# Five layers over 16 sequences on one core: the last 64 gate and up columns in one stationary and four column tiles, and the last layer's weights queued behind the first gate weights

## What was changed

In the weights of F the last 64 gate columns and the last 64 up columns lie side by side, so that the last chunk's base takes one stationary of 128 columns in place of two of 64, and gate and up come out one below the other in the partitions. The last chunk's low-rank part is four matmuls on column tiles of 32 in place of two of 64 columns. ScalarE and VectorE move the last chunk's results with two instructions of 64 partitions in place of one. The loads of F's weights (13 in place of 9, and so F waits for 13) leave the late weights and are issued behind the first return of the gate weights; the third sequence's query and context blocks and the second sequence's rows are issued ahead of the gate weights' store. What the first block did with the constants on VectorE and ScalarE moves into the main block, behind the first transpose on VectorE and ahead of everything on ScalarE, with semaphores of its own; TensorE waits for the constants where it first reads them.

```diff
 HEAD_SP = """
-A0 lq | A0 lc | A1 lq | A0 lx | A1 lc | M0 ws | M0 wb | A2 lq | A1 lx | A2 lc | A3 lq | A2 lx | C0 lm | C1 lm | M1 ws
+A0 lq | A0 lc | A1 lq | A0 lx | A1 lc | A2 lq | A1 lx | M0 ws | M0 wb | A2 lc | A3 lq | A2 lx | C0 lm | C1 lm | M1 ws
...
+        def columns(f, m):
+
+            return m * (FC - 1) * P + f * P if f < FC - 1 else 2 * (FC - 1) * P
...
-                dve.wait_ge(w_c, 16 * 6)
-                nc.vector.tensor_copy(ident_b[:, :], ident)
-                nc.vector.tensor_copy(mask_b[:, :], mask[:, :])
-                nc.vector.tensor_scalar(bq0_eo[:, 0, :], bqk0[:, 0:KC], even, None, ALU.mult)
-                nc.vector.tensor_scalar(bq0_eo[:, 1, :], bqk0[:, 0:KC], odd, None, ALU.mult)
-                nc.vector.tensor_tensor(simsq[:, :, :], simn[:, :, :], simn[:, :, :], ALU.mult)
-                dve.wait_ge(pre_act, 1)
-                nc.vector.tensor_scalar(sig[:, :], sig[:, :], 1.0, None, ALU.add).then_inc(pre_dve, 1)
-                dve.wait_ge(pre_dve, 1)
-                nc.vector.reciprocal(sig[:, :], sig[:, :])
...
-                act.wait_ge(w_c, 16 * 6)
-                nc.scalar.activation(sig[:, :], sig[:, :], ACT.Exp, scale=-1.0).then_inc(pre_act, 1)
...
-                    load(wgu[:, :, :], f_gu.rearrange("(c p) n -> p c n", p=P), w_f)
+
+                def last_weights():
+                    def whole_last(dst, src):
+                        n = (FC - 1) * P
+                        src = src.rearrange("p (m n) -> p m n", m=2)
+                        load(dst[:, 0:2 * n].rearrange("p (m n) -> p m n", m=2), src[:, :, 0:n], w_f)
+                        load(dst[:, 2 * n:2 * DFF].rearrange("p (m n) -> p m n", m=2), src[:, :, n:DFF], w_f)
+
+                    for c in range(KC):
+                        whole_last(wgu[:, c, :], f_gu[c * P:(c + 1) * P, :])
                     load(wd[:, 0:FC - 1, :], f_d[0:(FC - 1) * P, :].rearrange("(c p) n -> p c n", p=P), w_f)
                     load(wd[0:ffc(FC - 1), FC - 1, :], f_d[(FC - 1) * P:DFF, :], w_f)
                     load(wr[:, :, :], f_r.rearrange("(c p) n -> p c n", p=P), w_f)
                     load(wa[:, :, :], f_a.rearrange("(c p) n -> p c n", p=P), w_f)
-                    load(wb[:, :], f_b, w_f)
+                    whole_last(wb[:, :], f_b)
                     load(wad[:, 0:FC - 1, :], f_ad[0:(FC - 1) * P, :].rearrange("(c p) n -> p c n", p=P), w_f)
                     load(wad[0:ffc(FC - 1), FC - 1, :], f_ad[(FC - 1) * P:DFF, :], w_f)
                     load(wbd[:, :], f_bd, w_f)
...
                         load(M.wbc[:, g, :], gate[G * g:G * g + G, :].rearrange("e t -> (e t)").unsqueeze(0).broadcast_to([P, BANK]), M.w_ld[g // 2])
+                    if M.turn == 0:
+                        last_weights()
...
                     if A.turn == 0:
+                        pe.wait_ge(w_c, 16 * 6)
                         for c in range(KC):
                             nc.tensor.transpose(b[:, D + c * P:D + (c + 1) * P], bv0[:, c * P:(c + 1) * P], ident)
...
                 def f_base(f):
...
                     b = opened(f"F b.{f}", F.base_sb, f + 1)
-                    w = ffc(f)
-                    for m in range(2):
+                    for m in range(1 if f == FC - 1 else 2):
+                        o = columns(f, m)
                         for c in range(KC):
-                            o = m * DFF + f * P
-                            mm = nc.tensor.matmul(b[0:w, m * P:(m + 1) * P], wgu[:, c, o:o + w], F.xT[:, c, :],
+                            mm = nc.tensor.matmul(b[:, m * P:(m + 1) * P], wgu[:, c, o:o + P], F.xT[:, c, :],
                                                   start=(c == 0), stop=(c == KC - 1))
                     mm.then_inc(F.base_ps, 1)
 
                 def f_lora(f):
                     pe.wait_ge(F.xam_sb, nth(F.xam_sb, 1))
                     b = opened(f"F l.{f}", F.lora_sb, f + 1)
-                    w = ffc(f)
-                    for m in range(2):
-                        o = m * DFF + f * P
-                        mm = nc.tensor.matmul(b[0:w, m * 2 * P:(m + 1) * 2 * P], wb[:, o:o + w], xam[:, m, :, :], start=True, stop=True)
+                    if f < FC - 1:
+                        for m in range(2):
+                            o = columns(f, m)
+                            mm = nc.tensor.matmul(b[:, m * 2 * P:(m + 1) * 2 * P], wb[:, o:o + P], xam[:, m, :, :], start=True, stop=True)
+                    else:
+                        for n in range(G):
+                            o = columns(f, 0) + 32 * n
+                            mm = nc.tensor.matmul(b[32 * n:32 * n + 32, 0:2 * P], wb[:, o:o + 32], xam[:, n // 2, :, :], start=True, stop=True,
+                                                  tile_position=(0, 32 * n), skip_group_check=True)
                     mm.then_inc(F.lora_ps, 1)
...
+                def gate_exp():
+                    act.wait_ge(w_c, 16 * 6)
+                    nc.scalar.activation(sig[:, :], sig[:, :], ACT.Exp, scale=-1.0).then_inc(gate_exp0, 1)
+
                 def a_q():
                     act.wait_ge(A.q_ps, nth(A.q_ps, 1))
-                    if A.turn:
+                    if A.turn == 0:
+                        act.wait_ge(const_sb, 1)
+                    else:
                         act.wait_ge(A.y_sb, nth(A.y_sb, 0))
...
-                    w = ffc(f)
-                    nc.scalar.activation(F.gu[0:w, :, f % GU, 0, :], bank(f"F b.{f}")[0:w, 0:2 * P].rearrange("p (m t) -> p m t", m=2),
-                                         ACT.Copy).then_inc(F.base_sb, 1)
+                    if f < FC - 1:
+                        a = nc.scalar.activation(F.gu[:, :, f % GU, 0, :], bank(f"F b.{f}")[:, 0:2 * P].rearrange("p (m t) -> p m t", m=2), ACT.Copy)
+                    else:
+                        w = ffc(f)
+                        for m in range(2):
+                            a = nc.scalar.activation(F.gu[0:w, m, f % GU, 0, :], bank(f"F b.{f}")[m * w:(m + 1) * w, 0:P], ACT.Copy)
+                    a.then_inc(F.base_sb, 1)
...
+                gate_exp()
...
+                def constants():
+                    dve.wait_ge(w_c, 16 * 6)
+                    nc.vector.tensor_scalar(bq0_eo[:, 0, :], bqk0[:, 0:KC], even, None, ALU.mult)
+                    nc.vector.tensor_scalar(bq0_eo[:, 1, :], bqk0[:, 0:KC], odd, None, ALU.mult).then_inc(const_sb, 1)
+                    nc.vector.tensor_copy(ident_b[:, :], ident)
+                    nc.vector.tensor_copy(mask_b[:, :], mask[:, :])
+                    nc.vector.tensor_tensor(simsq[:, :, :], simn[:, :, :], simn[:, :, :], ALU.mult).then_inc(const_sb, 1)
+                    dve.wait_ge(gate_exp0, 1)
+                    then(nc.vector.tensor_scalar(sig[:, :], sig[:, :], 1.0, None, ALU.add))
+                    then(nc.vector.reciprocal(sig[:, :], sig[:, :]))
+
                 def a_x0_turned():
                     if A.turn:
                         dve.wait_ge(A.score_ps, nth(A.score_ps, -G))
                     dve.wait_ge(A.xq_ld, nth(A.xq_ld, 16 * G))
                     nc.vector.transpose(flat(A.xT), A.xq[:, :]).then_inc(A.xT0_sb, 1)
+                    if A.turn == 0:
+                        constants()
...
                 def f_lora(f):
-                    w = ffc(f)
                     dve.wait_ge(F.base_sb, nth(F.base_sb, f + 1))
                     dve.wait_ge(F.lora_ps, nth(F.lora_ps, f + 1))
-                    nc.vector.tensor_tensor(F.gu[0:w, :, f % GU, 1:3, :], bank(f"F l.{f}")[0:w, :].rearrange("p (m s t) -> p m s t", m=2, s=2),
-                                            F.gu[0:w, :, f % GU, 0:1, :].broadcast_to([w, 2, 2, P]), ALU.add).then_inc(F.lora_sb, 1)
+                    if f < FC - 1:
+                        v = nc.vector.tensor_tensor(F.gu[:, :, f % GU, 1:3, :], bank(f"F l.{f}")[:, :].rearrange("p (m s t) -> p m s t", m=2, s=2),
+                                                    F.gu[:, :, f % GU, 0:1, :].broadcast_to([P, 2, 2, P]), ALU.add)
+                    else:
+                        w = ffc(f)
+                        for m in range(2):
+                            v = nc.vector.tensor_tensor(F.gu[0:w, m, f % GU, 1:3, :],
+                                                        bank(f"F l.{f}")[m * w:(m + 1) * w, 0:2 * P].rearrange("p (s t) -> p s t", s=2),
+                                                        F.gu[0:w, m, f % GU, 0:1, :].broadcast_to([w, 2, P]), ALU.add)
+                    v.then_inc(F.lora_sb, 1)
```

More of the change, by code:

```diff
@@ L275, in decoder @@
         alone_ps = sem("alone_ps")
-        pre_dve, pre_act = [sem(f"pre_{n}") for n in ("dve", "act")]
+        gate_exp0, const_sb = sem("gate_exp0"), sem("const_sb")
         bvT_sb, norm_sb, inverse_sb, simn_sb = [sem(n) for n in ("bvT_sb", "norm_sb", "inverse_sb", "simn_sb")]
@@ L674, in a_values0 @@
                     if A.turn == 0:
+                        pe.wait_ge(const_sb, 2)
                         for c in range(KC):
```

(2 more changed lines are left out.)

## The program it belongs to

```python
x = _layernorm(x + _L0_attn_ref(x, L0_attn_w_qkv, L0_attn_b_qkv, L0_attn_w_out, L0_attn_b_out), axis=-1)
x = _layernorm(x + _L0_xattn_ref(x, ctx_2048, ctx_2048), axis=-1)
x = _layernorm(x + _L0_ffn_ref(x, L0_ffn_sim_matrix, L0_ffn_gates, L0_ffn_q_proj, ...), axis=-1)
x = _layernorm(x + _L1_attn_ref(x, L1_attn_Wq, L1_attn_Wk, L1_attn_Wv, L1_attn_Wo), axis=-1)
x = _layernorm(x + _L1_xattn_ref(x, ctx_2048, ctx_2048, mask_BxS2_ff1, L1_xattn_Wq, ...), axis=-1)
x = _layernorm(x + _L1_ffn_ref(x, L1_ffn_Wg, L1_ffn_Wu, L1_ffn_Wd, L1_ffn_Wr, ...), axis=-1)
```

```python
gate_base = xf @ Wg.T
up_base = xf @ Wu.T
base_out = jax.nn.silu(gate_base) * up_base @ Wd.T
...
g_lora = xf @ Ag_e.T @ Bg_e.T * SCALING
u_lora = xf @ Au_e.T @ Bu_e.T * SCALING
h = jax.nn.silu(gate_base + g_lora) * (up_base + u_lora)
d_delta = h @ Ad_e.T @ Bd_e.T * SCALING
```

## Baseline

| | before |
|---|---|
| time, median of 3 runs | 1296.45 us (1296.32 to 1302.03) |
| the profiled execution, its own time and its span | 1299.34 us, span 1297.4 us |
| TensorE matmul (PE), busy | 1203.9 us, 93% |
| TensorE weight load (PEld), busy | 911.2 us, 70% |
| VectorE (DVE), busy | 992.9 us, 77% |
| ScalarE (ACT), busy | 675.8 us, 52% |
| GpSimd (POOL), busy | 459.8 us, 35% |
| PE's share of the chain that ended last | 73% |
| DMA over the span | 44.75 MB, mean 34 GB/s |
| granted TensorE clock, mean | 0.963 of full speed |

### One profiled run, no edit

One profiled execution on the slowest core, in us unless ns is written; L12 is line 12 of the kernel. 1 busy time (PEld: TensorE's weight loads), 2 busy tenths in 40 slices (PEclk: granted clock), 3 DMA queues, 4 the chain that ended last, 5 costly groups with the idle time before them and its releaser, 6 DMA issues.

```text
span 1297.4 us, 25580 instructions
## 1 busy us (share of the span) xinstructions
PE 1203.9 (93%) x9194; PEld 911.2 (70%) x9194; DVE 992.9 (77%) x2210; ACT 675.8 (52%) x2495; POOL 459.8 (35%) x581
## 2 busy tenths in 40 slices
PE   4577999999999999999999999999999999999967
PEld 3445687686868677786868677686867768676855
DVE  5445778788988878787997878888897777886443
ACT  3323448364655647364555747364655736454442
POOL 0133324334343434433343533433442442434312
PEclk8588899999999999999999999999999999999988
DMA  6830100010010101010010101010010101001000
GB/s 214 265 97 1 34 17 34 17 38 2 17 38 17 38 17 39 11 45 2 17 38 18 38 17 38 7 41 8 17 38 17 39 3 37 8 1 38 5 1 9
DMA packets 69758, 44.75 MB, mean 34 GB/s; under 512 B 47233, under 2 KB 59521, under 8 KB 69633
## 3 DMA queue, kind: packets, MB, share of 16 engines
q1 hardware_dynamic: 68640, 42.80, 11.4%
q10 hardware_dynamic: 992, 0.31, 0.1%
HBM read 40.87 MB, written 2.23 MB: 33 GB/s over the span
## 4 chain that ended last, share of the span: by engine, by line
PE 73%; DVE 12%; ACT 8%; issue 4%; POOL 1%; DMA 1%; SPq 0%; DVEq 0%; POOLq 0%; ACTq 0%
PE ps L724 23%; PE ps L590 7%; PE ps L596 6%; ACT a_probs L972 6%; PE ps L892 6%; PE ps L882 6%; PE ps L625 3%; PE ps L902 3%; DVE probsT L1228 3%; PE ps L606 3%; PE ps L905 3%; PE ps L581 3%; PE ps L752 2%; PE ps L782 2%; DVE b_xT L1372 2%
## 5 line engine op out<-in xcount | busy, mean ns | idle before, releaser
L724 PE MATMUL ps<-wmoe,m_wx 128*128 128x384 f32 x1024 | 346.2, 492 | 11.5 <-issue 8.3
L724 PEld LDWEIGHTS ps<-wmoe,m_wx 128*128 128x128 f32 x1024 | 192.5, 192 | 139.6 <-issue 18.1
L972 ACT ACTIVATE a_probs<-a_probs,a_nmax 128x128 f32<-128x128 f32 x512 | 197.7, 388 | 63.4 <-DVE a_nmax L1208 63.4
L1137 POOL TENSOR_TENSOR m_wx<-m_wbc,m_xT 128x512 f32<-128x512 f32 x128 | 162.4, 1274 | 187.0 <-PE ps L724 140.9
L1228 DVE STREAM_TRANSPOSE probsT<-a_probs 32x512 f32<-32x512 f32 x300 | 210.3, 701 | 8.4 <-ACT a_probs L972 4.2
L1159 POOL TENSOR_TENSOR f_gu<-f_gu 128x384 f32<-128x384 f32 x96 | 94.0, 1001 | 120.6 <-ACT f_gu L1056 120.1
L752 PE MATMUL ps<-wmo,m_wbc 128*128 128x256 f32 x512 | 118.7, 386 | 1.8 <-POOL m_wbc L1144 1.8
L752 PEld LDWEIGHTS ps<-wmo,m_wbc 128*128 128x128 f32 x512 | 97.0, 192 | 16.6 <-issue 2.0
L1228 DVE STREAM_TRANSPOSE probsT<-b_probs 32x512 f32<-32x512 f32 x150 | 104.9, 699 | 2.1
L1106 POOL TENSOR_TENSOR a_ve<-a_mv,eps 128x1 f32<-128x1 f32 x32 | 6.2, 194 | 275.8 <-DVE a_mv L1194 275.8
L1001 ACT ACTIVATE m_qkv<-ps 128x128 f32<-128x128 f32 x16 | 4.4, 277 | 187.5 <-PE ps L724 187.5
(11 more groups left out here) (246 smaller groups left out, 2207.6 us busy)
## 6 DMA issues: line engine op xcount, KB each, us to landing
m_wbc<-gate_weights SPq DMA_DIRECT2D x64, 256.0 KB, 3.8
wmoe<-in_moe_qkv SPq DMA_DIRECT2D x8, 768.0 KB, 10.6
a_xq<-in_x SPq DMA_DIRECT2D x64, 32.0 KB, 2.2
a_cq<-in_ctx SPq DMA_DIRECT2D x64, 32.0 KB, 2.2
a_xin<-in_x SPq DMA_DIRECT2D x16, 128.0 KB, 2.3
a_cx<-in_ctx SPq DMA_DIRECT2D x16, 128.0 KB, 2.0
wmo<-in_moe_o SPq DMA_DIRECT2D x1, 2048.0 KB, 21.1
out<-f_res SPq DMA_DIRECT2D x16, 128.0 KB, 4.1
```

What stands on the lines that cost most here:

```text
L724: mm = nc.tensor.matmul(b[:, 0:3 * H0], M.wx[:, n % RING, j * P:(j + 1) * P], wmoe[:, c, G * g + j, :], start=(n == 0 and j == 0), stop=(n ...
L972: a = nc.scalar.activation(p, p, ACT.Exp, bias=S.nmax[:, 4 * j + n:4 * j + n + 1], accum_out=S.rsum[:, h:h + 1])
L1137: nc.gpsimd.tensor_tensor(M.wx[:, n % RING, :].rearrange("p (j t) -> p j t", j=G), M.wbc[:, g, :].rearrange("p (j t) -> p j t", j=G), M.xT ...
```

## On the chip

The kernel now needs 1.1% less time.

The changed kernel takes 1282.19 us (median of four runs, 1281.46 to 1284.29); the ratio to the kernel before is 0.9885 (95% interval 0.9863 to 0.9907), so it is 1.2% faster, by 14.3 us of the medians. The profiled execution spans 1280.4 us, 17.0 less than before: more than 14.3, since before's profiled execution lay 2.9 us above its median. A fourth execution of the kernel before, of 1774.13 us, is left out of its median of three.

What follows compares the result with a forecast made beforehand. The prediction took TensorE, 93% busy, to bound the kernel. It summed 13 us (chunk), 6 (head's loads) and 1.5 (earlier start) to 20.5 us, so 1276, or 1277 us with a little lost to clock and waits; range 1268 to 1288 us.

Steps and rivals of the forecast that it cites:

- the chunk 13 us: Last of six gate-and-up chunks: 15.7 us of TensorE time freed over 16 sequences, of which 13 us was expected to arrive.
- the head 7.5: Kernel's head: 6 us from moving the last layer's weights behind the gate weights, 1.5 us from an earlier first transpose.
- the earlier start: At the start: without the constants in the first block, the first transpose waits for its own data, perhaps 1.5 us earlier.
- Freed time: Last chunk on TensorE: 8.2 us off the base and 7.5 us off the low-rank part, together 15.7 us.
- What arrived: Last chunk: freed TensorE time should mostly leave the kernel's time, 13 of 15.7 us after small extra instructions and new waits.
- The other side: Periods: ScalarE, VectorE and GpSimd bind, extra instructions are paid, moved weights delay later loads; about 1300 us; slower given 0.03.
- The rival's first half: Periods bound by the round trip through ScalarE, VectorE and GpSimd, so freed TensorE time becomes idle; no separate size or chance.

## Looking back

### Why the prediction held in its direction and missed in one term

**The cause of the gain.** The kernel became faster by 14.3 us because its head became shorter, and because each sequence costs TensorE less in the last layer. With the last layer's loads back ahead of the gate weights the kernel took 1291.17 us, with the constants back in the first block 1286.1 us, with the old last chunk 1287.45 us, against 1282.19 us with all three: the order of the loads is the largest part. The range, 1268 to 1288 us, holds the time; the forecast of 1277 us is 5 us too low. The prediction gave the chunk 13 us and the head 7.5; in the trace the 15 sequences behind the first expert result gained 7.4 and the head 8.8, so that the second miss hides part of the first.

**The head: right, and somewhat under-priced.** The prediction read the 8.3 us in which TensorE stood idle before the first expert matmuls as gate weights queued behind the last layer's weights (3.7 MB in its words, 3560 KB by the issues' sizes), and counted 6 us for moving these and 1.5 us for the earlier start. The idle time fell to 2.78 us, the first transpose came 1.66 us earlier, and at the first sequence's expert result the trace is 8.8 us ahead. With the loads alone put back the idle time was 9.63 us and the first expert result 7.2 us later; with the constants alone put back it was 3.6 us later. The first transpose moved by what was counted, but the two terms were worth more at the first expert result than 6 and 1.5 us, the start's most. The queue held the gate weights twice: before, they were ready at 58.4 us, stored at 64.64 and read back from 69.94; now they are ready at 56.2, stored at 58.74 and read back from 62.00. The eight block loads now issued first do cost: the store is issued right behind the last of them and the rows that follow, 2.5 us after its data are ready. That was not tried without them.

**Freed time: right.** The prediction priced the chunk at 15.7 us of TensorE. The profile's groups show 7.2 us less in the base and 6.1 us less in the low-rank part, 13.3 in all. By the starts of consecutive matmuls over nine periods, the old low-rank part takes 1.01 us a sequence and the four column tiles 0.57, and half of the base's 1.02 us goes (the new base takes 0.53 us in the kernel with VectorE's routing one step earlier, where the matmul behind it did not wait): 0.95 us, or 15.2 in 16 sequences. Four column tiles do run side by side: their records start 7 ns apart, four by four. One matmul of 256 columns has two records 0.216 us apart, so four in a row would take an estimated 1.73 us by these rows; they take 0.57. The Trainium skill (TensorE: Matmul & The Clock Gate, "Why this matters for your kernels") gives 2.38 times for three tiles of 32 columns. The estimated 3.0 times for four tiles here is in line with it.

**What arrived: the step that failed.** The prediction kept 13 of the 15.7 us and gave only 2.7 to extra instructions and new waits, because the page has TensorE 93% busy (its tenths reach 9 from the fifth slice on; the fourth, which the prediction counts in, has 7, and nothing hangs on it). The period, the time from one sequence to the next in mid-kernel, fell from 73.60 us by 0.57, not by 0.95, and putting the old chunk back cost 5.3 us. Steps with no recorded idle time had waits in them all the same. In one period of the changed kernel, TensorE's timeline reads:

```profile
485.98 0.69 PE L887 MATMUL ps<-f_xT,wgu 128*128 128x128 f32 x4
486.76 0.67 PE L912 MATMUL ps<-f_gu,wad 128*128 128x256 f32 x2
...
489.43 0.27 PE L721 MATMUL ps<-cst,m_pT 128*16 128x128 f32 x1
...
492.97 0.70 PE L912 MATMUL ps<-f_gu,wad 128*128 128x256 f32 x2
...
493.94 0.69 PE L912 MATMUL ps<-f_gu,wad 128*128 128x256 f32 x2
```

The last base chunk starts at 485.98 us and the down matmul not until 486.76: 0.78 us for four records that need half of 1.02. Over the nine periods the mean of this step (from the start of its first matmul to the start of the next group) is the same 0.78 us, and the fourth and the fifth down matmul take 0.53 us each to the next start, in place of 0.43 before. These three places hold 0.47 us; smaller differences of both signs bring it to the 0.38 us that did not arrive. The other engines in the same stretch, VectorE, ScalarE and GpSimd:

```profile
486.43 0.22 DVE L1336 SCALAR_TENSOR_TENSOR m_sm<-ps,m_rn,sig 128x16 f32<-128x16 f32 x1
486.69 0.36 DVE L1338 TENSOR_SCALAR m_sm<-m_sm 128x16 f32<-128x16 f32 x1
...
489.08 0.23 DVE L1351 TENSOR_SCALAR m_pT<-m_sm,m_one 128x16 f32<-128x16 f32 x1
```

```profile
489.73 0.27 ACT L975 ACTIVATE m_p<-ps 16x128 f32<-16x128 f32 x1 [0.53 <-PE ps L721]
490.02 1.28 ACT L1076 ACT_TABLE_LOAD   x1
491.31 0.53 ACT L1076 ACTIVATE f_gu<-f_gu 128x384 f32<-128x384 f32 x1
```

```profile
484.10 2.92 POOL L1180 TENSOR_TENSOR f_gu<-f_gu 128x384 f32<-128x384 f32 x3 [0.95 <-ACT f_gu L1076]
491.92 2.91 POOL L1180 TENSOR_TENSOR f_gu<-f_gu 128x384 f32<-128x384 f32 x3 [4.89 <-ACT f_gu L1076]
```

The first down matmul waits for L1336, VectorE's first routing instruction, which reads the logits out of its bank until 486.65 us. GpSimd's third product ends at 487.02 us, and so does L1338, the second routing instruction (487.05). Behind it come the rest of the routing, to 489.31, TensorE's transpose at 489.43, ScalarE's copy and its table load of 1.28 us, the fourth SiLU, GpSimd's last three products back to back, and the last down matmuls, each of which waits for its product. This chain of four engines was there before the change, shorter than TensorE's own work beside it. From the transpose to the fourth down matmul TensorE took 3.95 us before; its own work there is now 3.51 us (measured where GpSimd's products are short), and with the chain beside it it takes 3.55 (medians of nine periods). Ahead of it, the transpose started 0.46 us behind the routing's end before, in the same period, now 0.12. The freed time was used up to there, and the rest became waiting.

Taking away suspects one by one shows it; the shortest of the nine periods is the steadiest measure, 72.39 us in the changed kernel. With one copy and one addition for the last chunk, in place of two each, it stayed at 72.39 us. With another bank for the first down matmul, that matmul started 0.14 us earlier, the transpose behind it waited longer, and the shortest period stayed at 72.38. With GpSimd's products cut to a third of their columns the waits of the fourth and the fifth down matmul went, the shortest period fell to 72.16 us, the kernel took 1277.68 us, and L1338 fell from 0.36 to 0.17 us. With both it fell to 72.00, more than the two apart: one wait had hidden behind the other. That VectorE's small instruction waits for GpSimd's product to end is the reading of these rows: L1338 ended 0.03 us behind the product in all nine periods, before the change and after, and with the routing started 0.26 us earlier (counted from the first mask ahead of it) it took 0.62 us and ended no earlier. The Trainium skill (SBUF — State Buffer, "Who interferes with whom") says that VectorE and GpSimd share a port pair that one of them holds for a whole instruction, and that a `tensor_scalar` on VectorE, which L1338 is, can need it; the three durations, 0.17, 0.36 and 0.62 us, agree.

**The other side.** The prediction's rival, that the extra instructions are paid and the moved weights delay what is behind them, did not come about. The extra instructions cost nothing that the period shows, and the changed kernel has no wait for the token mask in the head's chain, where the one before has 3.88 us. The rival's first half, freed time that becomes idle behind the other engines, is what happened to 0.38 of 0.95 us a sequence.

What stays open is how the 5.3 us of the chunk split between the 11 alike periods (0.57 us each would be 6.3) and head and tail, where single stretches vary by up to 2 us from trace to trace.

### What to carry to other kernels

A load that nothing needs for a hundred microseconds belongs behind a small round trip through the same queue: that alone was the largest part here. Before an engine's busy share is taken as "what I free, I gain", look at the stretch where it is freed: start-to-start times of the instructions there, and the slack of the chain that runs beside it over the other engines, cap the gain. When one wait is taken away and nothing comes of it, another may stand right behind it; take both away before the first is called harmless. Moving one step of an in-order list earlier also moves the step it displaces; follow what that one frees.

### What the runs showed of the hardware that was not expected

- A VectorE instruction on 16 columns takes 0.174 us alone, 0.360 us in the median of the changed kernel and 0.617 us when it is started earlier under the same GpSimd product, and ends 0.03 us behind that product in all nine periods of each.
- A stationary of 64 columns is no cheaper than one of 128: over nine periods its records within a step start 109 ns apart in the base and 216 in the low-rank part (medians), those of 128 columns 112 and 216.
- A group that shows no idle time before it can hold waits: the last base chunk has no recorded wait, and took 0.78 us for 0.51 us of work. The start-to-start times show them.
